# A gated graph network on one core: another order of the work within a slot

## What was changed

On PE the aggregation for the next step goes from behind r's product to behind the candidate's. On DVE the slot becomes v, state, t, sum, g_lo, and then the small jobs, with statistics and norm stages no longer split in two. On ACT the cast of the state goes behind r. Some small jobs get another slot number, so that their inputs are there.

```diff
     SPREAD = {11: 3, 16: 4, 34: 5, 39: 6}
-    PEAKS = {12: 3, 17: 4, 36: 5, 41: 6}
-    EXPS = {12: 3, 17: 4, 36: 5, 41: 6}
+    PEAKS = {12: 3, 17: 4, 35: 5, 40: 6}
+    EXPS = {12: 3, 17: 4, 35: 5, 40: 6}
...
-    FOLD_LOW = {4: 2, 6: 3, 8: 4}
+    FOLD_LOW = {3: 2, 5: 3, 7: 4}
...
                 three_pass(P_r, gate(u_hi[l], GR), gate(u_lo[l], GR), *g, False, True).then_inc(s_r, 1)
-                if s + 1 < STEPS:
-                    aggregate(s + 1)
                 if s >= 1:
                     pe.wait_ge(s_zsig, done(s - 1))
                 three_pass(P_z, gate(whh_hi, GZ), gate(whh_lo, GZ), *h, True, False)
                 if s >= 2:
                     pe.wait_ge(s_h, done(s - 2))
                 three_pass(P_in[s % 2], gate(u_hi[l], GN), gate(u_lo[l], GN), *g, True, True).then_inc(s_in, 1)
+                if s + 1 < STEPS:
+                    aggregate(s + 1)
                 three_pass(P_z, gate(u_hi[l], GZ), gate(u_lo[l], GZ), *g, False, True).then_inc(s_z, 1)
...
-                if s + SPLIT < STEPS:
-                    state_high(s + SPLIT)
                 if s in UNSCALE_EARLY:
                     unscale(UNSCALE_EARLY[s], range(PER_TILE))
                 r_gate(s)
+                if s + SPLIT < STEPS:
+                    state_high(s + SPLIT)
                 if s + 1 < STEPS:
                     aggregate_high(s + 1)
...
                 if s >= 1:
                     minus_change(s - 1)
+                    new_state(s - 1)
+                reset_hidden(s)
+                if s == END - 1:
+                    row_stats(11, (0, 1, 2, 3))
+                candidate(s)
+                if s + 1 < STEPS:
+                    aggregate_low(s + 1)
                 if s in ADJACENCY:
                     adjacency(ADJACENCY[s])
                 if s in FOLD_LOW:
                     fold_low(P_T, FOLD_LOW[s])
                 if s in PEAKS:
                     peaks_of(P_T, PEAKS[s])
-                if s in STATS:
-                    row_stats(STATS[s], (0, 1))
-                if s in CHAIN:
-                    batch, first = CHAIN[s]
-                    for i in (first, first + 1):
-                        norm_stage(batch, i)
-                if s == END - 1:
-                    row_stats(11, (0, 1, 2, 3))
-                reset_hidden(s)
-                if s + 1 < STEPS:
-                    aggregate_low(s + 1)
-                candidate(s)
-                if s >= 1:
-                    new_state(s - 1)
                 if s in LARGEST:
                     largest(LARGEST[s])
...
                 if s in STATS:
-                    row_stats(STATS[s], (2, 3))
+                    row_stats(STATS[s], (0, 1, 2, 3))
                 if s in CHAIN:
                     batch, first = CHAIN[s]
-                    for i in range(first + 2, min(first + 4, CHAIN_STAGES)):
+                    for i in range(first, min(first + 4, CHAIN_STAGES)):
                         norm_stage(batch, i)
```

## What the kernel has to compute

```python
A = (adj != 0).astype(x.dtype)
h = x
for l in range(5):
    m = jnp.einsum('bnd,de->bne', h, weight[l])
    agg = jnp.einsum('bij,bid->bjd', A, m)
    gi = agg @ w_ih.T + b_ih          # split into i_r, i_z, i_n
    gh = h @ w_hh.T + b_hh            # split into h_r, h_z, h_n
    r = jax.nn.sigmoid(i_r + h_r)
    z = jax.nn.sigmoid(i_z + h_z)
    n = jnp.tanh(i_n + r * h_n)
    h = (1.0 - z) * n + z * h
out = layernorm(x + h * mask[..., None])
```

## Where the time went without the edit

| | |
|---|---|
| time of the profiled execution | 398.28 us, span 396.5 us |
| busy: PE, DVE, ACT, POOL | 92%, 87%, 72%, 61% of the span |
| PE busy from 140 to 200 us | 60.00 us |
| DVE: v, state, t, sum, g_lo | 691, 740, 747, 687, 679 ns |
| ACT: z, n, r, cast of the state, cast of the aggregate | 779, 746, 779, 610, 578 ns |
| chain that ended last | PE 67%, DVE 21%, issue 6%, ACT 3% |

### Profiler output for the unedited kernel

One profiled execution on the slowest core, in us unless ns is written; L12 is line 12 of the kernel. 1 busy time (PEld: TensorE's weight loads), 2 busy tenths in 40 slices (PEclk: granted clock), 3 DMA queues, 4 the chain that ended last, 5 costly groups with the idle time before them and its releaser, 6 DMA issues.

```text
span 396.5 us, 6851 instructions
## 1 busy us (share of the span) xinstructions
PE 366.2 (92%) x2173; PEld 187.9 (47%) x2173; DVE 344.4 (87%) x646; ACT 286.0 (72%) x489; POOL 240.8 (61%) x262
## 2 busy tenths in 40 slices
PE   3599999999999999999999999999998999999930
PEld 2255555554455555555555545545544444555510
DVE  7778778999987779989998978998999999787795
ACT  2577677767888687777787888768877667867742
POOL 1455445556476447574674757559877677875452
PEclk9999999999999999999999999999999999999985
DMA  9764446544465465545432333222443344545004
GB/s 245 149 132 109 107 110 130 134 108 107 110 131 133 108 124 128 123 107 121 81 66 55 57 75 57 55 53 55 87 82 82 83 87 94 100 109 104 0 0 133
DMA packets 119251, 38.95 MB, mean 98 GB/s; under 512 B 85680, under 2 KB 119088, under 8 KB 119216
## 3 DMA queue, kind: packets, MB, share of 16 engines
q1 hardware_dynamic: 119216, 38.52, 45.4%
HBM read 13.34 MB, written 4.19 MB: 44 GB/s over the span
## 4 chain that ended last, share of the span: by engine, by line
PE 67%; DVE 21%; issue 6%; ACT 3%; DMA 1%; DVEq 0%; SPq 0%; ACTq 0%
PE P_r L310 6%; PE P_r L311 6%; PE P_z L312 6%; PE P_r L312 6%; PE P_z L311 6%; PE P_z L310 6%; DVE t_sb L536 4%; PE P_hn L310 3%; PE P_agg L322 3%; PE P_agg L324 3%; PE P_hn L311 3%; PE P_hn L312 3%; PE P_in L312 3%; PE P_in L310 3%; PE P_in L311 3%
## 5 line engine op out<-in xcount | busy, mean ns | idle before, releaser
L760 POOL TENSOR_TENSOR e_sb<-z_sb,hT 128x512 f32<-128x512 f32 x80 | 101.6, 1270 | 107.4 <-ACT z_sb L418 107.3
L765 POOL TENSOR_TENSOR h_parts<-hT,h_parts 128x512 f16<-128x512 f32 x80 | 93.4, 1167 | 35.0 <-ACT h_parts L448 34.7
L418 ACT ACTIVATE z_sb<-P_z,bias_rz,scale 128x512 f32<-128x512 f32 x80 | 62.3, 779 | 57.7 <-PE P_z L312 57.1
L536 DVE SCALAR_TENSOR_TENSOR t_sb<-P_hn,scale,r_sb 128x512 f32<-128x512 f32 x80 | 59.8, 747 | 28.6 <-ACT r_sb L427 28.0
L432 ACT ACTIVATE P_in<-P_in,columns_sb,scale 128x512 f32<-128x512 f32 x80 | 59.7, 746 | 24.9 <-DVE P_in L542 24.7
L521 DVE SCALAR_TENSOR_TENSOR P_in<-z_sb,P_in 128x512 f32<-128x512 f32 x80 | 55.3, 691 | 12.5 <-ACT P_in L432 12.3
L427 ACT ACTIVATE r_sb<-P_r,bias_rz,scale 128x512 f32<-128x512 f32 x80 | 62.3, 779 | 4.2 <-PE P_r L312 3.4
L528 DVE SCALAR_TENSOR_TENSOR hT<-P_in,scale,e_sb 128x512 f32<-128x512 f32 x80 | 59.2, 740 | 0.1
L547 DVE TENSOR_TENSOR g_lo<-P_agg,g_hi 128x512 f16<-128x512 f32 x80 | 54.3, 679 | 1.6 <-ACT g_hi L439 1.6
L542 DVE TENSOR_TENSOR P_in<-P_in,t_sb 128x512 f32<-128x512 f32 x80 | 55.0, 687 | 0.1
L448 ACT CAST h_parts<-hT 128x512 f16<-128x512 f32 x80 | 48.8, 610 | 0.1
(11 more groups left out here) (108 smaller groups left out, 720.4 us busy)
## 6 DMA issues: line engine op xcount, KB each, us to landing
hT<-in_xT SPq DMA_DIRECT2D x16, 256.0 KB, 3.1
adj_sb<-in_adj SPq DMA_DIRECT2D x16, 256.0 KB, 3.9
nodes<-in_x SPq DMA_DIRECT2D x16, 256.0 KB, 3.1
out_h<-nodes SPq DMA_DIRECT2D x16, 256.0 KB, 2.5
h_nodes<-h_parts SPq DMA_TRANSPOSE x80, 3.1
w_sb<-in_w_T SPq DMA_DIRECT2D x1, 384.0 KB, 3.4
wT_sb<-in_weightT SPq DMA_DIRECT2D x1, 320.0 KB, 4.3
columns_sb<-in_columns SPq DMA_DIRECT2D x1, 35.0 KB, 4.4
```

Of the source, the lines that this page charges most:

```text
L418: nc.scalar.activation(z_sb[step % 2][:, :], P_z[:, :], ACT.Sigmoid, bias=column(bias_rz, 1), scale=scale_col(step, OUT)).then_inc(s_zsig, 1)
L536: nc.vector.scalar_tensor_tensor(out=t_sb[step % 2][:, :], in0=P_hn[:, :], scalar=scale_col(step, BHN), in1=r_sb[step % 2][:, :], op0=ALU. ...
L760: nc.gpsimd.tensor_tensor(e_sb[step % 2][:, :], z_sb[step % 2][:, :], hT[TILE[step]][:, :], ALU.mult).then_inc(s_e, 1)
L765: nc.gpsimd.tensor_tensor(lo(h_parts[buf(step)]), hT[TILE[step]][:, :], hi(h_parts[buf(step)]), ALU.subtract).then_inc(s_hlo, 1)
```

## Measured

Change in run time: +2.7%.

The changed kernel takes 410.0 us (median of four runs, 409.63 to 410.32) against 399.19 us before on the same chip, a ratio of 1.0269 (95% interval 1.0249 to 1.0288). The profiled execution took 409.98 us, span 408.2 us.

A forecast was written before the change was run, and what follows sets the result against it. The prediction took TensorE to bound the kernel between start and tail. Overlapping extras of 17 us, less 3 recovered, made it 14 us slower: 413 us, range 400 to 427.

The forecast's parts named there:

- TensorE is the bound, and little could be won: TensorE's products run without a gap in most slots; only repeated wait is for t, 3.1 us in nine places, 0.8%.
- The margin: Plain slot: g_lo ends at 215.2 without handoffs, its product is due at 215.59; some 0.3 us left, against 1.26 before.
- which slots overrun the margin: Slots with extra work on ScalarE, GpSimd or VectorE exceed g_lo's room; overlapping costs taken as 17 us in all.
- start scaling: ScalarE, 0.73 us long: pushes z back about 0.65 us and costs 0.35; 11 starts, 4 us.
- each half of a finished tile's unscaling: ScalarE: a half unscale costs nearly as much as a start scaling's 0.35 us; 10 of them, 3 us.
- a whole one: ScalarE: a whole unscale costs about 0.9 us; 6 of them, 5 us.
- each residual on GpSimd: With the state's low part later, a 1.27 us residual delays e about 0.7 us, stall 0.4; 13 residuals, 5 us.
- a few more: VectorE's statistics, chains and scalings: a few more us, overlapping the other extras.
- The sign and the range: Whole kernel: slower 0.80, within 0.5% 0.10, faster by over 0.5% 0.10; 400 to 427 us.
- a delay early in the slot now reaches TensorE through VectorE's row: Late z or e passes through state, t, sum and g_lo (0.74, 0.75, 0.69, 0.68 us) to TensorE's product.
- The cast's move: ScalarE's cast ends only at slot's end; GpSimd's low part of the state comes later, behind r and the cast.

## Review

### Why the prediction was right

- **What happened, and the main cause.** The kernel became 2.7% slower, 410.0 us against 399.2, because of VectorE's new order. Both the new state and the sum (candidate plus t) now stand between v = (z-1)n, the slot's first operation there, and g_lo, the low part of the aggregate, which TensorE reads next. So any delay of v, or of the product e = z*h that GpSimd makes for the state, reaches TensorE. One move shows it: with the state put behind g_lo in the changed kernel it took 400.0 us, a ratio of 1.0014 to the kernel before. VectorE's order alone, with the other engines as before, took 412.7 us; the aggregation's move alone 400.1 us.
- **TensorE is the bound, and little could be won.** Right in kind: the waits for t (the reset part of the candidate, made by VectorE), 3.1 us before, fell to 0.9 us. But 3.1 us was too small a ceiling. Before the change the first product of the aggregate in each slot already started 5.7 us late in all; the view of waits hides part of each gap.
- **The margin.** The prediction put g_lo's lead over its product at some 0.3 us instead of 1.26. Right: 0.33 us in a plain slot. But the lead is not what decides. The aggregation's later place alone cut it to 0.43 us, and that kernel took 400.1 us; with the state behind g_lo it was 0.43 us too, at 400.0. What counts is the room ahead of t: with the state behind g_lo, VectorE was free 0.81 us before r came even in a slot with a late e; in the changed kernel t followed the state at once and took over its delay.
- **The step that failed: which slots overrun the margin.** The prediction charged 0.35 us to each start scaling of a new tile on ScalarE, nearly as much to each half of a finished tile's unscaling there, 0.9 to a whole one and 0.4 to each residual on GpSimd, 17 us by its sum, and left only "a few more" for VectorE's own small jobs. In the changed kernel start scalings delayed z by 0.38 us, not 0.65, and cost 0.04 to 0.11 us where nothing else ran. Half unscalings cost nothing that can be read. Whole ones delayed z by 0.76 us, mostly in slots that a transpose lengthens, and cost at most 0.1 us in those where nothing else was late. A residual alone cost up to 0.16 us. In their place VectorE's small jobs behind one slot's g_lo held back v of the next and cost 11.8 us in 19 slots. The late e cost 3.3 us, of which 2.2 us in the two slots where GpSimd had scalings and a residual in a row. These sums are gross; set against them are the 5.7 us of late starts before the change, where the prediction took off 3.
- **The time.** 413 us was forecast, 410.0 measured. The sign and the range held, and so did the thought that a delay early in the slot now reaches TensorE through VectorE's row. That the total came so near is luck: overpriced slots of ScalarE and underpriced slots of VectorE made up for each other.
- **The cast's move.** The prediction counted it as a cost, through GpSimd's later low part of the state. The late e was there, but with ScalarE's cast of the state put back ahead of r in the changed kernel it took 414.9 us: beside VectorE's new order the cast's move saved time.

### What to carry to other kernels

On an in-order engine, count the room of the operation that feeds the bottleneck over everything that stands before it in its queue, inputs from other engines included; work whose reader comes only in a later slot (here the state) belongs behind it. A lead read in a plain slot is not this room: 0.43 us of it went with 400.0 us when the state stood behind g_lo, and with 404.0 us when the sum did instead. Costs of moves in one queue need not add up: the state in the row without the sum cost 1.0%, the sum without the state 0.1%, both together 2.7%. Put a delay down to the engine whose operation starts late, by comparing starts slot by slot; a wait view of a pipelined engine shows only part of it.

### What the runs showed of the hardware

Small VectorE operations with both inputs in SBUF, 0.17 us by themselves, were held while GpSimd's e or low part of the state ran, and ended with it, after up to 1.32 us: 330.52 to 331.84 beside 330.54 to 331.80 in the changed kernel, and two in a row, of 1.25 and 1.19 us, with ScalarE's cast of the state put back ahead of r. v, state, t, sum and g_lo, which each read a PSUM bank, kept 0.68 to 0.75 us. The Trainium skill, SBUF — State Buffer, section "Who interferes with whom", says that a VectorE instruction with two SBUF inputs contends with a GpSimd instruction that reads SBUF. The trace agrees, with these 1.32 against 0.17 us. That the gap between GpSimd's two operations is what the later cast won is read from traces, and no run isolated it.

In a plain slot of the changed kernel an operation of VectorE that needs the one before it started later than one that does not: sum 0.85 us after t's start (374.53 to 375.38), g_lo 0.60 us after sum's, at 375.98, when sum was drawn to 376.08. The Trainium skill, Perfetto Trace Analysis, section "DVE / Act Engine Instruction", puts the reported end at the acknowledgement of the write, and lets the next instruction begin before it; the overlap of sum and g_lo agrees.

In the kernel with the cast put back, after TensorE had waited 1.85 and 0.57 us in one slot, its products were drawn 0.61 us long from 304.57 on. The granted clock was 0.83 from 300 to 310 us, and 0.50, the 1.2 GHz level, from 305 to 307; it was 1.00 in the 10 us before and after. The window from 300 to 310, us, busy time (and instructions) of PE, PEld, DVE, ACT, POOL, granted clock, DMA share, GB/s:

```profile
300.00:310.00 10.00, 7.58 (x36) 3.29 (x34) 8.52 (x20) 5.47 (x11) 5.08 (x7) 0.83 0.37 78
```

Eight products, from 304.57 to 307.88, came some 0.41 us apart instead of 0.22. That is an estimated 1.6 us of this execution, on top of the waits. Not every long stall was followed by a slower stretch: with VectorE's order alone one product started 2.09 us late, and the granted clock stayed at 1.00.
